# First keys written in place, and a first batch with its own order of work, in a fused attention and expert kernel

**Profile.** The page is one execution under the profiler, slowest core; times in us unless marked ns, Lnnn a source line. Parts: engine busy times, 40 slices in busy tenths (PEclk is TensorE's granted clock), DMA queues, the critical chain, the costliest instruction groups (busy, mean ns, idle before and its releaser), DMA issues.

```text
span 470.3 us, 13100 instructions
## 1 busy us (share of the span) xinstructions
PE 403.9 (86%) x4094; PEld 238.1 (51%) x4094; DVE 319.8 (68%) x1036; ACT 333.9 (71%) x1174; POOL 212.2 (45%) x419
## 2 busy tenths in 40 slices
PE   5816899999999999999999999999998983886980
PEld 2503445455455645564555456455644541665870
DVE  5235647687787978797878688777977894462330
ACT  2204859888887979798979888897987892646740
POOL 5023335134635471556246443731371254277773
PEclk9975979999999999999999999999998996999995
DMA  7280112213021321223121311120130001487630
GB/s 212 47 282 32 47 21 71 47 45 91 12 82 45 89 55 35 59 75 90 45 50 39 90 45 45 24 67 6 39 82 10 2 1 45 124 252 231 205 104 26
DMA packets 43470, 34.90 MB, mean 74 GB/s; under 512 B 22022, under 2 KB 39567, under 8 KB 43440
## 3 DMA queue, kind: packets, MB, share of 16 engines
q1 hardware_dynamic: 39408, 25.41, 20.2%
q0 software_dynamic: 3456, 8.60, 5.1%
q10 hardware_dynamic: 576, 0.53, 0.4%
HBM read 17.00 MB, written 10.57 MB: 59 GB/s over the span
## 4 chain that ended last, share of the span: by engine, by line
PE 50%; issue 17%; ACT 11%; POOL 8%; DVE 7%; DMA 3%; SPq 2%; POOLq 0%; ACTq 0%; DVEq 0%
PE scores_ps L822 14%; ACT probs L1102 8%; PE attn_ps L859 7%; PE misc_ps L718 7%; PE misc_ps L737 5%; DVE neg_max L1351 5%; PE misc_ps L750 5%; PE scores_ps L1040 3%; PE attn_ps L1040 3%; PE scores_ps L838 2%; PE misc_ps L675 2%; POOL out_x L655 2%; POOL regions L573 2%; DMA probs<-regions 1%; POOL v_scaled L599 1%
## 5 line engine op out<-in xcount | busy, mean ns | idle before, releaser
L1102 ACT ACTIVATE probs<-scores_ps,neg_max 128x192 f32<-128x192 f32 (+7 forms) x512 | 251.2, 510 | 66.1 <-DVE neg_max L1351 60.4
L1351 DVE TENSOR_REDUCE neg_max<-scores_ps 128x1 f32<-128x192 f32 (+7 forms) x512 | 207.3, 444 | 66.1 <-PE scores_ps L838 65.6
L822 PE MATMUL scores_ps<-queriesT,keys 32*128 32x384 f32 (+7 forms) x1024 | 108.9, 452 | 11.5 <-ACT probs L1102 11.3
L1102 ACT ACTIVATION_READ_ACCUMULATOR probs<-scores_ps,neg_max 128x1 f32 x512 | 109.0, 213 | 0.0
L583 POOL TENSOR_TENSOR z_parted<-head_half,z_inv 128x16 f32<-128x16 f32 (+1 forms) x80 | 16.9, 211 | 176.1 <-DVE z_inv L1358 175.9
L859 PE MATMUL attn_ps<-probs,v_scaled 128*32 128x512 f32 (+7 forms) x1024 | 80.9, 423 | 6.3 <-POOL v_scaled L599 6.3
L822 PEld LDWEIGHTS scores_ps<-queriesT,keys 32*128 32x128 f32 x1024 | 50.0, 186 | 55.1 <-ACT probs L1102 48.1
L599 POOL TENSOR_TENSOR v_scaled<-v_rows,z_parted 128x128 f32<-128x128 f32 x128 | 49.6, 403 | 16.3 <-POOL z_parted L583 14.0
L655 POOL DMA_INDIRECT out_x<-probs x39 | 38.0, 976 | 13.6 <-issue 8.8
L838 PEld LDWEIGHTS scores_ps<-causal_bf,mask_rows 32*128 32x128 bf16 x640 | 23.8, 94 | 23.9 <-issue 13.2
L573 POOL DMA_INDIRECT regions<-x_rows,dest x32 | 31.5, 986 | 9.5 <-issue 9.5
(11 more groups left out here) (176 smaller groups left out, 484.9 us busy)
## 6 DMA issues: line engine op xcount, KB each, us to landing
probs<-regions SPq DMA_DIRECT2D x39, 130.0 KB, 2.5
ctx_in<-in_ctx SPq DMA_DIRECT2D x8, 512.0 KB, 3.4
x_ring<-in_x SPq DMA_DIRECT2D x8, 512.0 KB, 4.2
keys<-stage SPq DMA_DIRECT2D x128, 32.0 KB, 2.1
queriesT<-stage SPq DMA_DIRECT2D x14, 256.0 KB, 2.4
expert_rows<-in_L_ffn_expert_w SPq DMA_DIRECT2D x1, 2048.0 KB, 11.0
out_x<-probs POOLq DMA_INDIRECT x39, 2.5
regions<-padding ACTq DMA_DIRECT2D x4, 130.0 KB
```

The lines of the kernel that those rows point to most:

```text
L822: product = nc.tensor.matmul(score_columns(tiles[g] + m, queries(kb)), keys[h][rows, kb].rearrange("p s k -> p (s k)"), queriesT[h][rows, ...
L1102: nc.scalar.activation(probs[:, slot, g, 0:L], score_columns(n, L), ACT.Exp, bias=neg_max[:, slot, g:g + 1], accum_out=z_sum[:, slot, g:g ...
L1351: nc.vector.tensor_reduce(neg_max[:, blk % RING, g:g + 1], score_columns(n, queries(KEY_BLOCKS[blk % NKB])), AX_X, ALU.max, negate=True).t ...
```

**Timings so far.**

| what | value |
|---|---|
| median of 3 runs | 470.71 us |
| lowest and highest | 470.05 and 471.27 us |
| the profiled execution's own time | 472.09 us |
| its span in the profile | 470.3 us |
| mean granted TensorE clock | 0.949 of full |

**Task.**

```python
def _L0_xattn_ref(q, k, v, w_q, b_q, w_k, b_k, w_v, b_v, w_o, b_o):
    qh = (q @ w_q + b_q).reshape(B, T, H, nd).transpose(0, 2, 1, 3)
    kh = (k @ w_k + b_k).reshape(B, T, H, nd).transpose(0, 2, 1, 3)
    vh = (v @ w_v + b_v).reshape(B, T, H, nd).transpose(0, 2, 1, 3)
    score = jnp.einsum('bhqd,bhkd->bhqk', qh, kh) / jnp.sqrt(jnp.float32(nd))
    causal = jnp.tril(jnp.ones((T, T), dtype=bool))
    score = jnp.where(causal, score, -jnp.inf)
    attn = jax.nn.softmax(score, axis=-2)
    out = jnp.einsum('bhqk,bhkd->bhqd', attn, vh)
    out = out.transpose(0, 2, 1, 3).reshape(B, T, D)
    return out @ w_o + b_o

def _L0_ffn_ref(x, gate_w, expert_w):
    scores = jnp.einsum('bsh,eh->bse', x, gate_w)
    chosen = jnp.argmax(scores, axis=-1)
    onehot = jax.nn.one_hot(chosen, gate_w.shape[0], dtype=x.dtype)
    expert_out = jnp.einsum('bsh,efh->bsef', x, expert_w)
    return x + jnp.einsum('bsef,bse->bsf', expert_out, onehot)

x = x + jnp.tanh(g_xattn[0]) * _L0_xattn_ref(_layernorm(x), ctx_1024, ctx_1024, ...)
x = x + jnp.tanh(g_ffn[0]) * _L0_ffn_ref(_layernorm(x), gate_w, expert_w)
```

**Change tried.**

- The first batch's keys are no longer staged and moved by 16 DMAs: VectorE writes them from PSUM into `keys[h]`, all 128 partitions, twice for a half, adding the bias and multiplying by a column that is 1 in the rows of one head of a pair and 0 in the others (`head_rows`, made from the identity). These writes also give the zeros, so the two memsets go.
- The first x, w_q and b_q are loaded from ScalarE's DMA queue at its start. The load of the second x moves from behind the key DMAs to just behind w_k on SyncE's queue. The gates' load moves behind the second context.
- Ahead of the rounds only K0 and Q0 are projected. K1 and Q1 come between rounds 0 and 1 of batch 0, V of batch 0 after round 1, and the gate's transpose after round 3. The preparation of batch 1 in TensorE's, ScalarE's and VectorE's programs moves some rounds later in batch 0 (its x transposes from round 0 to 2, Q0 from 1 to 3, its context from 2 and 3 to 4, K0 from 4 to 5). The statistics of the second x lie among the first maxima.
- ScalarE copies both halves of the first transposed context.
- In every batch but the first, two of GpSimd's four scatters stand ahead of the scaling of round 8's V, where all four stood behind it.

```diff
@@ SyncE
             load_ctx(0)
             load_bias(bk, b_k, wk_loaded)
             load_weights(wk, w_k, wk_loaded)
-            load_x(0)
-            load_bias(bq, b_q, wq_loaded)
-            load_weights(wq, w_q, wq_loaded)
+            load_x(1)
             sp.dma_start(gate_rows[:], gate_w).then_inc(experts_in, 16)
-            for i, g in enumerate((g_xattn, g_ffn)):
-                sp.dma_start(gates_in[:, i:i + 1], on_all(g)).then_inc(gates_loaded, 16)
             load_weights(wv, w_v, wv_loaded)
             sp.dma_start(bv_all[:], on_all(b_v)).then_inc(wv_loaded, 16)
             for k in range(KD):
                 sp.wait_ge(ctxT_filled[k], 1)
             load_ctx(1)
-            sp.wait_ge(keys_zeroed, KD)
-            load_half(0, 0)
-            load_half(0, 2)
+            for i, g in enumerate((g_xattn, g_ffn)):
+                sp.dma_start(gates_in[:, i:i + 1], on_all(g)).then_inc(gates_loaded, 16)
             load_weights(wo, w_o, wo_loaded)
             sp.dma_start(bo_all[:], on_all(b_o)).then_inc(wo_loaded, 16)
-            load_x(1)
+            sp.wait_ge(x_loaded, 16)
+            load_x(2)
@@ GpSimd
             def iteration(b, first=False, ln=True, last=False):
                 for rnd in range(BATCH_ROUNDS):
+                    if rnd == 9 and not first:
+                        scatter(b - 1, 0)
+                        scatter(b - 1, 1)
                     if rnd:
                         scale_round(b, rnd - 1)
...
-                    if rnd == 9 and not first:
-                        for t in range(TT):
-                            scatter(b - 1, t)
+                    if rnd == 9 and not first and not last:
+                        scatter(b - 1, 2)
+                        scatter(b - 1, 3)
@@ TensorE
+            def first_iteration():
+                scores(0, 0, True)
+                project(0, K1)
+                project(0, Q1)
+
+                scores(0, 1, True)
+                pe.wait_ge(wv_loaded, 32)
+                pe.wait_ge(proj_staged[K1], 1)
+                project_v(0, 1)
+                pe.wait_ge(proj_staged[Q1], 1)
+                project_v(0, 0)
+
+                scores(0, 2, True)
+                transpose_xhat(1, 0, True)
+                times_v(0, 0, True)
+                transpose_xhat(1, 1, True)
+
+                scores(0, 3, True)
+                times_v(0, 1)
+                project(1, Q0)
+                transpose_gate()
+
+                scores(0, 4, True)
+                transpose_ctx(1, 0, True)
+                times_v(0, 2)
+                transpose_ctx(1, 1, True)
+
+                scores(0, 5, True)
+                times_v(0, 3)
+                project(1, K0, True)
...
@@ TensorE, ahead of the rounds
             project(0, K0)
-            project(0, K1)
             transpose_xhat(0, 0)
             transpose_xhat(0, 1)
             pe.wait_ge(wq_scaled, 2)
             project(0, Q0)
-            project(0, Q1)
-            pe.wait_ge(gate_centred, 1)
-            for k in range(KD):
-                last = nc.tensor.transpose(attn_ps[:, E * k:E * (k + 1)],
-                                           gate_rows[:, P * k:P * (k + 1)], identity[0:E, 0:E])
-            last.then_inc(gateT_filled, 1)
-            pe.wait_ge(wv_loaded, 32)
-            pe.wait_ge(gateT_copied, 1)
-            project_v(0, 0)
-            project_v(0, 1)
-            for j in range(4):
-                pe.wait_ge(proj_staged[j], 1)
             pe.wait_ge(mask_ready, 1)
             pe.wait_ge(consts_ready, 2)
-            iteration(0, first=True)
+            first_iteration()
@@ ScalarE, ahead of the rounds
-            copy(ctxT[:, 0, :], bank("ctx", 0, 0), ctxT_filled[0], 1, ctxT_copied[0])
+            act.dma_start(x_ring[:, 0:TT, :], x_t[0]).then_inc(x_first_loaded, 16)
+            act.dma_start(wq[:], w_q.rearrange("(k p) n -> p k n", p=P)).then_inc(wq_loaded, 16)
...
+            for k in range(KD):
+                copy(ctxT[:, k, :], bank("ctx", k, 0), ctxT_filled[k], 1, ctxT_copied[k])
@@ VectorE
+            def first_keys(h):
+                j = (K0, K1)[h]
+                dve.wait_ge(proj_filled[j], 1)
+                dve.wait_ge(wk_loaded, 48)
+                for head in range(2):
+                    last = nc.vector.tensor_scalar(keys[h][:, :, head, :],
+                                                   bank("proj", j, 0).rearrange("p (b k) -> p b k", k=KB),
+                                                   bk[:, h:h + 1], head_rows[:, head:head + 1],
+                                                   ALU.add, ALU.mult)
+                last.then_inc(proj_staged[j], 1)
+
+            def beginning(at):
+                if at in ((0, 1), (0, 2)):
+                    x_stats_of(1, 2 * at[1] - 2)
+                    x_stats_of(1, 2 * at[1] - 1)
+                if at == (0, 3):
+                    x_mean_var_of(1)
+                    first_keys(1)
+                    x_var_eps_of(1)
+                if at == (1, 1):
+                    choose_heads()
+                if at == (1, 2):
+                    copy_v(0, 1)
+                if at == (2, 0):
+                    copy_v(0, 0)
                 if at == (2, 3):
-                    x_var_eps_of(c)
+                    centre_gate()
+                if at == (3, 1):
+                    scale_wo()
...
-            for h in range(KD):
-                zero_keys(h)
+            find_heads()
             build_mask_rows()
-            copy_ctxT(0, 1)
             layernorm(0)
             normalise_first()
+            first_keys(0)
             copy_xhatT(0, 1)
-            centre_gate()
-            layernorm(1)
-            choose_heads()
-            for i in range(2):
-                copy_v(0, i)
-            dve.wait_ge(gateT_zeroed, 1)
             dve.wait_ge(consts_ready, 2)
             iteration(0, first=True)
```

More of the change, by code:

```diff
@@ L158, in attention_moe_kernel @@
         causal_bf = sb("causal_bf", [P, 2, KB], BF16)
+        head_parts = sb("head_parts", [P, PAIRS, 2])
+        head_rows = sb("head_rows", [P, 2])
         mask_rows = sb("mask_rows", [P, 2, 2, KB], BF16)
@@ L236, in attention_moe_kernel @@
         expert_rows_in = sem("expert_rows_in")
+        x_first_loaded = sem("x_first_loaded")
         x_loaded = sem("x_loaded")
@@ L241, in attention_moe_kernel @@
         bv_ready = sem("bv_ready")
-        keys_zeroed = sem("keys_zeroed")
+        head_step = sem("head_step")
         mask_zeroed = sem("mask_zeroed")
@@ L324, in bank @@
                 if kind == "proj":
-                    return scores_ps[:, 2 + i]
+                    return (scores_ps[:, 2], scores_ps[:, 3], misc_ps[:], attn_ps[:])[i]
                 return (misc_ps, attn_ps)[i if kind == "xhat" else 1 - i][:]
@@ L430, in _ @@
             sp.wait_ge(x_loaded, 32)
-            load_x(2)
             iteration(0, first=True)
@@ L610, in scale_round, with iteration @@
                     scale_v(b, blk)
-            def iteration(b, first=False, ln=True):
+            def iteration(b, first=False, ln=True, last=False):
                 for rnd in range(BATCH_ROUNDS):
+                    if rnd == 9 and not first:
+                        scatter(b - 1, 0)
+                        scatter(b - 1, 1)
                     if rnd:
@@ L617, in iteration @@
                         scale_round(b - 1, BATCH_ROUNDS - 1)
-                    if rnd == 3 and ln:
+                    if rnd == (6 if first else 3) and ln:
                         rstd_of(b + 2)
                         centre(b + 2, (0, 1))
-                    if rnd == 4 and ln:
+                    if rnd == (7 if first else 4) and ln:
                         centre(b + 2, (2, 3))
-                    if rnd == 5 and ln:
+                    if rnd == (8 if first else 5) and ln:
                         normalise_x(b + 2, (0, 1))
-                    if rnd == 6 and ln:
+                    if rnd == (9 if first else 6) and ln:
                         normalise_x(b + 2, (2, 3))
@@ L647, in _ @@
             iteration(B - 2, ln=False)
-            iteration(B - 1, ln=False)
+            iteration(B - 1, ln=False, last=True)
             scale_round(B - 1, BATCH_ROUNDS - 1)
+            scatter(B - 2, 2)
+            scatter(B - 2, 3)
             def store_tile(k):
@@ L682, in transpose_ctx @@
                 if not (isinstance(c, int) and c == 0):
-                    if k == 0:
+                    if k == 0 and first:
+                        pe.wait_ge(gateT_copied, 1)
+                    elif k == 0:
                         pe.wait_ge(proj_staged[Q0], c + 1)
@@ L815, in scores @@
                 if rnd % HALF_ROUNDS == 0:
-                    pe.wait_ge(half_loaded[h], 16 * (HALF_DMAS * b + KEYS_DMAS))
+                    if first:
+                        pe.wait_ge(proj_staged[(K0, K1)[h]], 1)
+                        pe.wait_ge(proj_staged[(Q0, Q1)[h]], 1)
+                    else:
```

(149 more changed lines are left out.)

**Predicted.** TensorE was taken as the limit: from 18.5 us over about 47 us it ends batch 0 at 65.5 us, 19 us earlier than 84.67 us. With the ending untouched, 470.7 - 19 = 452 us, range 446 to 460 us.

**Outcome.** Change in run time: -3.6%.

The changed kernel takes 453.32 us (median of 4 runs, 450.37 to 454.97), the kernel before 470.38 us in the same comparison (469.73 to 471.27). The ratio is 0.9635, with a 95% interval of 0.9587 to 0.9683. The profiled execution took 453.7 us, with a span of 451.9 us and a mean granted clock of 0.975.

A forecast was written before the change was run, and what follows sets the result against it.

The forecast's parts named there:

- one step: Start of batch 0: key DMAs, wait for the second x, and V, K1 and Q1 leave the first maximum's way, 15 us.
- The first exponential at 20 us: Start of batch 0: the first exponential was put at 20 us, 15 us earlier than 34.69 us.
- The queries: Chain from the first x over its normalised transposes and Q0: queries were put at 18 us, the scores behind them.
- What held it before: Before the first exponential: second x issued behind key DMAs taking 10.42 us, VectorE waiting 14.05 us with the first maximum behind.
- The end of batch 0: TensorE's last projection of batch 0 was put at 65.5 us, 19 us earlier than 84.67 us.
- a steady batch of 43.8 us: Rounds of batch 0: with K1, Q1 and V they hold about a steady batch's work, some 43.8 us.
- 3 us for a low clock and hand-overs: Allowance of 3 us on TensorE's stretch from 18.5 us to the end of batch 0.
- the 45.5 us of the forecast: Stretch from the first exponential, put at 20 us, to the end of batch 0, put at 65.5 us.
- The ending is untouched: The kernel's ending was taken as unchanged, so only the 19 us came off 470.7 us.
- the forecast's nothing for the scatters: Steady batches: moving two scatters on GpSimd, busy 18.69 us in that stretch, was counted as nothing.
- 452 us: Whole kernel: predicted time, 470.7 - 19, range 446 to 460 us, with 0.96 for faster.
- the forecast's sum: TensorE from 18.5 us over about 47 us to 65.5 us, 19 us earlier; then 470.7 - 19 = 452 us.

**Why the time came out as forecast, and what the forecast had wrong.**

**The main cause.** The kernel before had its second and third x loads in the issue queue of SyncE behind sixteen key DMAs, which took 10.42 us to issue, and VectorE's in-order program had the statistics of the second x ahead of its first maximum and those of the third among the first ones. VectorE waited 14.05 us for the second x. The two loads in the kernel before:

```profile
24.57 0.44 SPq L355 DMA_DIRECT2D x_ring<-in_x  x1
...
30.08 0.39 SPq L355 DMA_DIRECT2D x_ring<-in_x  x1
```

With these two loads moved forward, keys staged and moved by DMA and the order of work as before, the kernel takes 455.4 us, a ratio of 0.9674, while the whole change gives 0.9635. So two moved loads give 3.26 of the 3.65 per cent. With the key DMAs taken out of the queue, the keys written in place, and every load in its old order the ratio is 0.9732, as the same loads then go at 8.70 and 15.67 us. With sixteen DMAs of that form put back ahead of the loads of the changed kernel, it takes 462.4 us and loses 9 us of its 17.

**The keys written in place: no gain of their own.** The kernel with the keys in place and the loads in their old order took 458.7 us, the one with the key DMAs kept and the two loads moved 455.4 us, in one comparison. So writing the keys in place helped by clearing the queue and by nothing else that shows, and in the old order of work it came out 3 us behind. The forecast counted the key DMAs, the late load and the order of work as one step and had no price for each.

The Trainium skill, in "DMA: Bandwidth & Descriptors", section "Issuing engines are not separate DMA queues", says that DMAs from several engines share the same 16 DMA engines, and that issuing from several saves only the sequencer's issue time, "usually small relative to the DMA itself". No run here shows the sharing by itself; a kernel with the first x and w_q issued by ScalarE, the keys in place, the later x loads moved and the old order of work took 458.2 us, one with only the keys in place 458.7 us. The second half is a poor guide here: one issue took 0.65 us, where a key DMA landed in a median of 2.1 us, but sixteen in a row took 10.42 us, and what stood behind them was late by this.

**The first exponential at 20 us: right.** It runs at 19.84 us. The queries were forecast for 18 us and are staged at 16.96 + 0.69 = 17.65 us.

**What held it before: half right.** The forecast named the wait for the second x behind the key DMAs, 14.05 us, and counted the third x for nothing. With the second x alone moved, VectorE waited 9.02 us for the third, and the kernel gained 0.9 per cent, where 3 had been expected of it. That the forecast came out in spite of this is luck: the change moves both loads. A wait read from one trace shows only the load that came last; what stands behind it in the same queue has to be read too.

**The end of batch 0: right to 2 us.** The forecast put the end of batch 0 at 65.5 us, the trace shows 63.75 us. It took batch 0 for a steady batch of 43.8 us and added 3 us for a low clock and hand-overs. The first part is right: from its first scores at 17.80 us to its end TensorE was busy 42.1 us, in the next batch 41.8 us. The 3 us were too much: the stretch took 45.95 us, 2.1 us more than a steady batch, and the granted clock was 1.00 in all of it. From the first exponential it took 43.9 us, not the 45.5 us of the forecast. Before, that stretch took 50.0 us, in part because TensorE had fallen to its low level. These are windows of the kernel before, and the last one that of the changed kernel (busy us of TensorE, its weight loads, VectorE, ScalarE, GpSimd; granted clock; DMA share; GB/s):

```profile
32.00:36.00 4.00, 0.00 (x0) 0.00 (x0) 2.51 (x10) 0.78 (x2) 3.73 (x6) 0.50 1.00 324
36.00:40.00 4.00, 1.11 (x4) 0.73 (x5) 0.83 (x2) 0.00 (x0) 2.65 (x5) 0.50 0.13 45
40.00:44.00 4.00, 3.99 (x29) 2.78 (x30) 2.54 (x7) 2.71 (x7) 0.00 (x0) 0.50 0.00 2
```

```profile
40.00:44.00 4.00, 3.89 (x51) 2.46 (x55) 3.23 (x9) 2.13 (x8) 0.98 (x3) 1.00 0.08 11
```

TensorE is idle from 32 to 36 us, and the granted clock of 0.50, 1.2 GHz, still holds at 40 to 44 us, with TensorE busy all the time: 29 matmuls where the changed kernel does 51 at 2.4 GHz. These are not the same matmuls, but K0 of the second batch is the same work in both, and it took 3.39 us before and 1.91 us after. That agrees with the Trainium skill, "TensorE: Matmul & The Clock Gate", section "What's actually happening", by which the gate halves the clock according to how busy TensorE has been of late. The late loads were thus paid twice, once in idle time and once in slow matmuls behind it.

**The new order of work: worth less than it shows.** With all loads and keys of the change, but K1, Q1, V and the gate still ahead of the rounds and the scatters in their old place, the kernel takes 458.2 us, its first exponential comes 6.8 us later, at 26.65 us, and its batch 0 ends 7.4 us later than with the new order. The time differs by only 4 to 5 us; of the rest, 1.9 us go in the ending, which took 123.0 us there and 124.85 us in the changed kernel. Against the kernel with just two loads moved, whose batch 0 ends 3.8 us later than the changed kernel's, the difference in time is about 2 us, and the intervals of the two ratios overlap. So what the keys in place and the new order add together to the two loads isn't settled: the runs allow from nothing to 4 us. The new order holds one more move, which the list of changes leaves out: GpSimd normalises the third x in rounds 6 to 9 of batch 0, where it did so in rounds 3 to 6.

**"The ending is untouched": wrong, by 2.1 us.** The figures here are from one execution of each kernel; the spans of the changed kernel's four went from 448.6 to 453.2 us. From the end of batch 6's last projection to the end of the span it takes 470.3 - 347.56 = 122.7 us before and 451.9 - 327.05 = 124.85 us after. The rows show where. Before, on the timeline (last scaled V, first loads of gathered rows, first two products with an expert):

```profile
345.61 1.95 PE L718 MATMUL misc_ps<-xhatT,wq 128*128 128x512 f32 x4 [0.54 <-ACT stage L1085]
...
395.44 0.40 POOL L599 TENSOR_TENSOR v_scaled<-v_rows,z_parted 128x128 f32<-128x128 f32 x1
...
399.01 15.46 SPq L450 DMA_DIRECT2D probs<-regions  x15
...
406.36 1.13 PE L1040 MATMUL scores_ps<-expertT,hT 128*128 x4 [0.44 <-ACT hT L1075]
...
408.81 1.12 PE L1040 MATMUL attn_ps<-expertT,hT 128*128 x4 [0.38 <-ACT hT L1075]
```

And after:

```profile
372.35 0.40 POOL L597 TENSOR_TENSOR v_scaled<-v_rows,z_parted 128x128 f32<-128x128 f32 x1
...
378.62 14.79 SPq L448 DMA_DIRECT2D probs<-regions  x15
...
385.80 2.07 PE L1084 MATMUL scores_ps<-expertT,hT 128*128 x4 [2.46 <-ACT hT L1119]
...
389.63 1.96 PE L1084 MATMUL attn_ps<-expertT,hT 128*128 x4
```

Counted from the end of batch 6's projections, the last V is scaled 2.6 us earlier (at 45.7, not 48.3 us), as two scatters now stand behind it. But the loads of rows wait for the last of those scatters and start at the same place (at 51.6 us, before at 51.5 us), so the first product with an expert also starts at the same place (58.8 us in both). TensorE did its output projection early and then waited, its granted clock was 0.50 from 385 to 389 us, and the first product took 2.07 us, not 1.13 us. The second ends at 64.5 us, before at 62.4 us: here the whole 2.1 us are lost. In the kernel before the low level fell on the output projection, for which nobody waited. With the old order of scatters the changed kernel took 453.9 us, which can't be told from 453.3 us, so the forecast's nothing for the scatters stands as far as the time shows. But that kernel's span behind batch 6 is also 124.8 us, lost elsewhere: its granted clock was 0.73 from 10 to 20 us behind batch 6's projections, where it was 0.85 in the two others, its last V is scaled 1.7 us later than in the kernel before, and its first product starts at 60.8 us. The kernel with sixteen DMAs put back, which has the new order and the new scatters, took 124.2 us there, with a second product of 1.90 us; the kernel before and the four others with the old order and the old scatters took 122.5 to 123.1 us. So in these eight executions the loss goes with the new order of work, and whether the scatters cause it wasn't settled.

**Why 452 us still came so near.** Batch 0 ended 1.75 us earlier than forecast, the ending took 2.1 us more and the steady batches 0.4 us more. These misses nearly cancel, and that is luck too.

**How much the two causes overlap.** With the late x loads put back, the new order of work and the keys in place keep a ratio of 0.9826, 8 to 9 us of gain; with the loads early they add about 2 us to what the loads alone give. The parts don't add up. The changed kernel has its first exponential 5.4 us ahead of the kernel with the two loads moved (19.84 and 25.20 us), but the new order moves 7.7 us of TensorE's work behind it, and from there to the end of batch 0 the changed kernel takes 43.9 us, the other 42.4 us. What limits that stretch wasn't isolated. TensorE was busy 40.1 us of the 43.9 us, but VectorE, which has no term in the forecast's sum, was busy 15.6 of the 16 us from 20 to 36 us. A part of the 8 to 9 us may also come from the third x, which in that kernel still goes ahead of the experts' weights; this wasn't run apart.

**What to carry to other kernels.**

When an engine waits for a load, read the issue queue in front of the load before making its consumer cheaper: here two lines that moved loads ahead of sixteen small DMAs gave 15 us in the kernel before, where the whole change gave 17, and putting the loads back behind such DMAs cost 9 us. Then look one load further, as removing one late load only shows the next one in the same queue. And ask what an idle stretch does to TensorE's clock behind it: here the wait was paid again in slow matmuls, and in the ending an output projection done early only left TensorE idle ahead of the products that others waited for.

**What the runs showed of the hardware.**

- Sixteen DMAs of 16 partitions and 32 KB each held SyncE's issue for 10.42 us, 0.65 us each, and 10.40 us where they moved w_k to an idle tile instead of the staged keys. A load of an x of 512 KB took 0.4 to 0.65 us to issue; but issued just behind the experts' 2 MB it held the queue for 3.94 us once (in the kernel with the second x alone moved). In the kernel before it took 0.39 us, 5 us behind them.
- At the start the granted clock of the records and the matmuls' pace differ. The changed kernel's first projection took 3.72 us at 8.94 us and the same form 1.95 us at 14.97 us, while the granted clock was 1.00 in both windows. So the slow pace at the start, that of K0 at the low level before (3.39 us), is seen in the durations alone:

```profile
8.94 3.72 PE L723 MATMUL scores_ps<-ctxT,wk 128*128 128x512 f32 x4 [1.06 <-DMA wk<-in_L_xattn_w_k]
...
14.97 1.95 PE L723 MATMUL scores_ps<-xhatT,wq 128*128 128x512 f32 x4 [1.44 <-DVE xhatT L1476]
```
